# A selective-scan layer with an FP4 feed-forward: the first chunk's convolution moved behind the projection, the weight quantisation moved to GpSimd

## The diff under test

For the first chunk TensorE computes only x·W_in (`project`), into two banks per half of 515 columns. The four taps are applied afterwards: for half 0 by VectorE, for half 1 the first by ScalarE and three by VectorE. The tap-scaled weights, which the other chunks still use, are made on GpSimd. VectorE keeps the first four small steps of the weight quantisation; GpSimd does the normalising, the two roundings and the scaling, the latter ones between its products of the first chunk. Three more states of the first chunk go to VectorE's list. The first x is transferred first, W_in and the packed parameters are issued by ScalarE, and the rest of the earlier tokens has a semaphore of its own. The first rows of B stand ahead of half of a convolution, and several `AT_` places are moved.

```diff
-VEC_STATES = ((0, 3, 8, 12), (1, 3, 8, 11, 14))
-AT_TAPS = 0
+VEC_STATES = ((0, 2, 5, 7, 9, 12, 14), (1, 3, 7, 11, 14))
+AT_TAPS = (0, 3, 2, 3)
-AT_Z = 4
-AT_R = (4, 6)
-AT_BC = (6, 7)
+AT_Z = 3
+AT_R = (5, 6)
+AT_BC = (6, 5)
-AT_SILU = (8, 7)
-AT_DT = (11, 10)
-AT_HIGH = (11, 9)
-AT_MID = (12, 12)
+AT_SILU = (8, 6)
+AT_DT = (10, 10)
+AT_HIGH = (10, 10)
+AT_MID = (13, 12)
-AT_CLAMP = (6, 7)
-AT_SOFTPLUS = (7, 9)
+AT_CLAMP = (7, 7)
+AT_SOFTPLUS = (8, 8)
-AT_U = (11, 11)
+AT_U = (10, 13)
+AT_QUANT = (6, 7, 9, 13)
-WARM_UP = 9
+WARM_UP = 12
+WARM_FIR = 14
...
+fir_bank = [wide(kd_banks, 2), wide(kd_banks, 0)]
...
 # SyncE's transfers
-for half in range(NH):
+sp.dma_start(pre_t[:, 0:first], x_pre[:, 0:first]).then_inc(first_loaded, 16)
+for half in reversed(range(NH)):
     at = slice(half * P, (half + 1) * P)
-    sp.dma_start(w_in[:, at], w_in_d[:, at]).then_inc(conv_loaded[half], 16)
-    sp.dma_start(taps_bc[:, at, :], ...).then_inc(conv_loaded[half], 16)
-    if half == 0:
-        sp.dma_start(pre_t[:, 0:first], x_pre[:, 0:first]).then_inc(first_loaded, 16)
-        sp.dma_start(packed[:, :], pack).then_inc(loaded, 16)
+    sp.dma_start(taps_bc[:, at, :], ...).then_inc(taps_loaded[half], 16)
+    if half == 1:
+        sp.dma_start(pre_t[:, first:], x_pre[:, first:]).then_inc(pre_loaded, 16)
...
 # TensorE
+def project(half):
+    bank = fir_bank[half]
+    mm(bank[:, 0:T], w_in[:, half * P:(half + 1) * P], pre_t[:, 0:T], start=True, stop=True)
+    mm(bank[:, T:T + HALO], w_in[:, half * P:(half + 1) * P], pre_t[:, T:T + HALO],
+       start=True, stop=True).then_inc(projected, 1)
...
 for half in range(NH):
-    conv(0, half, 0, range(NTAP))
+    project(half)
+stay_warm(b_bank[0], WARM_FIR)
 r(0, 0)
 bc(0, 0)
 conv(1, 1, 0, range(NTAP))
-conv(1, 1, 1, range(NTAP))
 for s in range(N_BROW):
     row(0, s)
+conv(1, 1, 1, range(NTAP))
...
 # ScalarE
+act.dma_start(w_in[:, 0:DI], w_in_d[:, 0:DI]).then_inc(w_loaded, 16)
+act.dma_start(packed[:, :], pack).then_inc(loaded, 16)
+nc.scalar.preload_act_table_set("silu_and_others")
...
-silu_x(0, 0)
-act.wait_ge(wq, Q_ABS - 1)
-fn(q_m[:, 0:WCOLS], q_n[:, 0:WCOLS], ACT.Abs, scale=MAGIC).then_inc(wq, 1)
-silu_x(0, 1)
+first_tap(1)
+silu_first(0)
+silu_first(1)
+exp_tables()
+negative_a()
 nc.scalar.copy(pick_row[:, :], pick[0:ROWS, :]).then_inc(pick_ready, 1)
-exp_tables()
-log_exp(0)
+exp_of(0, 0)
+exp_of(0, 1)
+log_of(0, 0)
 act.wait_ge(bc_high, 1)
 nc.scalar.copy(bc_parts[2 * NS:4 * NS, tokens(0)], bc_rest[2 * NS:4 * NS, 0:LEN[0]]).then_inc(bc_mid, 1)
+log_of(0, 1)
+act.wait_ge(wq, WQ_ABS - 1)
+fn(q_m[:, 0:WCOLS], q_n[:, 0:WCOLS], ACT.Abs, scale=MAGIC).then_inc(wq, 1)
...
 # VectorE
-for half in range(NH):
-    vec.wait_ge(conv_loaded[half], 32)
-    at = slice(half * P, (half + 1) * P)
-    for tap in range(NTAP):
-        last = V.tensor_tensor(w_conv[:, tap, at], w_in[:, at], taps_bc[:, at, tap], ALU.mult)
-    last.then_inc(wc_ready, 1)
 vec.wait_ge(loaded, 16)
+for half in range(NH):
+    vec.wait_ge(projected, half + 1)
+    x = xc[:, half, tokens(0)]
+    for tap in range(NTAP):
+        moved = fir_bank[half][:, HALO - tap:HALO - tap + T]
+        by = fir_taps[:, half, tap:tap + 1]
+        if tap > 0:
+            vec.wait_ge(fir[half], tap)
+            V.scalar_tensor_tensor(x, moved, by, x, ALU.mult, ALU.add).then_inc(fir[half], 1)
+        elif half == 0:
+            V.tensor_scalar(x, moved, by, None, ALU.mult).then_inc(fir[half], 1)
-for step in range(1, QSTEPS + 1):
-    if step != Q_ABS:
-        quantise_weights(step)
+V.tensor_reduce(w_scale, weight_blocks(w_raw), AX_X, ALU.max, apply_absolute_value=True).then_inc(wq, 1)
+V.tensor_scalar(w_scale, w_scale, 1.0 / 6.0, 1e-12, ALU.mult, ALU.max).then_inc(wq, 1)
+V.reciprocal(w_inv, w_scale).then_inc(wq, 1)
+V.tensor_scalar(w_inv, w_inv, SHRINK, None, ALU.mult).then_inc(wq, 1)
...
 # GpSimd
+for half in reversed(range(NH)):
+    ...
+    for tap in range(NTAP):
+        last = G.tensor_tensor(w_conv[:, tap, at], w_in[:, at], taps_bc[:, at, tap], ALU.mult)
+    last.then_inc(wc_ready, 1)
+...
+normalise_weights()
 dt_times_x(0)
 for c in range(N_PRE):
     for s in range(NS):
         if not is_vec(c, s):
             weigh_u(c, s)
+        if (c, s) == (0, AT_QUANT[0]): least_magnitude()
+        if (c, s) == (0, AT_QUANT[1]): round_weights(7)
+        if (c, s) == (0, AT_QUANT[2]): round_weights(8)
+        if (c, s) == (0, AT_QUANT[3]): scale_weights()
         if s == AT_U[c]: dt_times_x(c + 1)
```

More of the change, by code:

```diff
@@ L55 @@
 Q_FIRST = tuple(lo * FI // QB for lo, _ in GROUPS)
-VEC_STATES = ((0, 3, 8, 12), (1, 3, 8, 11, 14))
-AT_TAPS = 0
+VEC_STATES = ((0, 2, 5, 7, 9, 12, 14), (1, 3, 7, 11, 14))
+AT_TAPS = (0, 3, 2, 3)
 AT_SEG_TAPS = 0
-AT_Z = 4
-AT_R = (4, 6)
-AT_BC = (6, 7)
+AT_Z = 3
+AT_R = (5, 6)
+AT_BC = (6, 5)
 AT_LESS = (9, 9)
 AT_LESS2 = (9, 11)
-AT_SILU = (8, 7)
-AT_DT = (11, 10)
-AT_HIGH = (11, 9)
-AT_MID = (12, 12)
+AT_SILU = (8, 6)
+AT_DT = (10, 10)
+AT_HIGH = (10, 10)
+AT_MID = (13, 12)
 AT_THIRD = (15, 13)
-AT_CLAMP = (6, 7)
-AT_SOFTPLUS = (7, 9)
+AT_CLAMP = (7, 7)
+AT_SOFTPLUS = (8, 8)
 AT_LAG = 10
-AT_U = (11, 11)
+AT_U = (10, 13)
 AT_ZERO = 8
+AT_QUANT = (6, 7, 9, 13)
+WQ_STEPS = 10
+WQ_ABS = 6
 AT_TURN = 14
@@ L102 @@
 LAG = 2
-WARM_UP = 9
-WARM_HEAD = 20
+WARM_UP = 12
+WARM_FIR = 14
 WARM_X = (16, 0, 0, 0)
@@ L112 @@
 PACK = {}
-for _name, _width in (("conv_b", NH), ("dt_bias", NH), ("D", NH), ("valid", N_PRE_T // T), ("A_log", NH * NS),
+for _name, _width in (("conv_b", NH), ("taps", NH * NTAP), ("dt_bias", NH), ("D", NH), ("valid", N_PRE_T // T), ("A_log", NH * NS),
                       ("W_x", NH * (2 * NS + 1)), ("eye", P), ("pick", 2 * NS)):
@@ L175, in mamba_ffn_program @@
         conv_bias, dt_b, d_skip, valid, ident, pick = (param(n) for n in ("conv_b", "dt_bias", "D", "valid", "eye", "pick"))
-        a_log, w_x = param("A_log", NH), param("W_x", NH)
+        a_log, w_x, fir_taps = param("A_log", NH), param("W_x", NH), param("taps", NH)
         w_in = sb("w_in", [P, 2 * DI])
@@ L295, in mamba_ffn_program @@
         turn_h_at = [banks[0][:, 0:FP] for banks in first_banks]
-        conv_loaded = [sem(f"conv_loaded{half}") for half in range(NH)]
+        w_loaded = sem("w_loaded")
+        taps_loaded = [sem(f"taps_loaded{half}") for half in range(NH)]
+        pre_loaded = sem("pre_loaded")
         first_loaded = sem("first_loaded")
@@ L312, in mamba_ffn_program @@
         w_kept = sem("w_kept")
+        projected = sem("projected")
+        fir = [sem(f"fir{half}") for half in range(NH)]
         conv_done = [sem(f"conv_done{half}") for half in range(NH)]
@@ L380, in _ @@
             first = T + HALO
-            for half in range(NH):
+            sp.dma_start(pre_t[:, 0:first], x_pre[:, 0:first]).then_inc(first_loaded, 16)
+            for half in reversed(range(NH)):
                 at = slice(half * P, (half + 1) * P)
-                sp.dma_start(w_in[:, at], w_in_d[:, at]).then_inc(conv_loaded[half], 16)
-                sp.dma_start(taps_bc[:, at, :], taps[:, at, :].broadcast_to([P, P, NTAP])).then_inc(conv_loaded[half], 16)
-                if half == 0:
-                    sp.dma_start(pre_t[:, 0:first], x_pre[:, 0:first]).then_inc(first_loaded, 16)
-                    sp.dma_start(packed[:, :], pack).then_inc(loaded, 16)
+                sp.dma_start(taps_bc[:, at, :], taps[:, at, :].broadcast_to([P, P, NTAP])).then_inc(taps_loaded[half], 16)
+                if half == 1:
+                    sp.dma_start(pre_t[:, first:], x_pre[:, first:]).then_inc(pre_loaded, 16)
             sp.dma_start(w_raw[:, :], w_ffn).then_inc(ffn_loaded, 16)
             sp.dma_start(w_out[:, :, :], w_out_d).then_inc(ffn_loaded, 16)
-            sp.dma_start(pre_t[:, first:], x_pre[:, first:]).then_inc(x_loaded, 16)
             sp.dma_start(seg_t[:, :], x_seg).then_inc(x_loaded, 16)
@@ L406, in conv @@
                 if piece == 0 and taps[0] == 0:
-                    if c == 0:
-                        pe.wait_ge(wc_ready, half + 1)
                     if c == 1 and half == 0:
@@ L411, in conv @@
                         pe.wait_ge(bc_ready, 1)
+                        pe.wait_ge(wc_ready, NH)
                     if c == 1 and half == 1:
-                        pe.wait_ge(x_loaded, 48)
-                        pe.wait_ge(wc_ready, NH)
+                        pe.wait_ge(pre_loaded, 16)
+                        pe.wait_ge(wc_ready, 1)
+                        pe.wait_ge(fir[0], NTAP)
                     if c == SEG:
+                        pe.wait_ge(x_loaded, 32)
                         pe.wait_ge(lag_ready, N_PRE * NH)
@@ L446, in bc @@
                     pe.wait_ge(w_valid_ready, 1)
+                pe.wait_ge(xc_ready, (c + 1) * NH)
                 for half in range(NH):
@@ L503, in turn_weights @@
             def turn_weights(n):
-                pe.wait_ge(wq, QSTEPS)
+                pe.wait_ge(wq, WQ_STEPS)
                 if n == 0:
@@ L518, in _ @@
```

(132 more changed lines are left out.)

1 line of the change is left out of this document (removed).

## The program it belongs to

```python
def mamba(x):                               # x: (2, 2048, 128)
    x_branch, z = jnp.split(x @ W_in, 2, axis=-1)          # 256 channels each
    xc = silu(causal_depthwise_conv4(x_branch, conv_w) + conv_b)
    ssm = xc @ W_x                                          # B (16), C (16), dt (1)
    dt = softplus(ssm[..., -1:] + dt_bias)
    h = h * exp(dt * A) + (dt * xc)[:, :, None] * B         # scan over tokens, 16 states
    y = (einsum('bds,bs->bd', h, C) + xc * D_param) * silu(z)
    return y @ W_out

def fp4_quant_dequant(x):                   # blocks of 16 along the last dimension
    scale = max(max|x| / 6, 1e-12)
    return nearest(x / scale, {0, .5, 1, 1.5, 2, 3, 4, 6}) * scale

x = layernorm(x + mamba(x))
x = layernorm(x + fp4_ffn(x))               # gate, up (352 x 128), down (128 x 352)
```

## Where the time went without the edit

| what | us |
|---|---|
| time, median of 3 runs (216.15 to 216.76) | 216.7 |
| the profiled execution's own time | 215.7 |
| its span on the slowest core | 213.9 |
| VectorE busy | 179.5 (84%) |
| TensorE busy | 147.8 (69%) |
| GpSimd busy | 144.0 (67%) |
| ScalarE busy | 128.0 (60%) |

### Profiler output for the unedited kernel

The page is one execution under the profiler, slowest core; times in us unless marked ns, Lnnn a source line. Parts: engine busy times, 40 slices in busy tenths (PEclk is TensorE's granted clock), DMA queues, the critical chain, the costliest instruction groups (busy, mean ns, idle before and its releaser), DMA issues.

```text
span 213.9 us, 1684 instructions; the slowest of 8 cores (209.2 to 213.9 us)
## 1 busy us (share of the span) xinstructions
PE 147.8 (69%) x386; PEld 57.8 (27%) x386; DVE 179.5 (84%) x326; ACT 128.0 (60%) x185; POOL 144.0 (67%) x104
## 2 busy tenths in 40 slices
PE   7398977795932397746413459579788599888682
PEld 2242332230100042211000123123323142634571
DVE  0388979708999999969799899799999999679962
ACT  2325589796499865991897922648368166045332
POOL 1000169968479999999599930999999899150024
PEclk9999999969675569997855555757999999999967
DMA  5940000000000000000000000000000000000001
GB/s 93 293 164 0 0 0 2 0 5 0 0 0 0 0 0 0 2 0 2 0 0 0 0 0 0 0 0 3 2 0 0 0 0 0 0 2 0 5 0 49
DMA packets 2698, 3.31 MB, mean 15 GB/s; under 512 B 256, under 2 KB 1920, under 8 KB 2688
## 3 DMA queue, kind: packets, MB, share of 16 engines
q1 hardware_dynamic: 2688, 3.20, 5.3%
HBM read 2.94 MB, written 0.26 MB: 15 GB/s over the span
## 4 chain that ended last, share of the span: by engine, by line
POOL 27%; issue 23%; PE 22%; DVE 16%; ACT 8%; DMA 3%; POOLq 0%; SPq 0%; DVEq 0%; ACTq 0%
POOL weight L1171 17%; PE kd_banks L423 9%; POOL dt L1179 5%; PE kd_banks L449 4%; DVE lag L1020 3%; PE kd_banks L439 3%; ACT weight L733 3%; DMA taps_bc<-in_taps 3%; DVE weight L988 2%; ACT bc_parts L709 2%; DVE kd_banks L1004 1%; POOL rstd L1197 1%; ACT xc L697 1%; DVE row_banks L970 1%; PE row_banks L499 1%
## 5 line engine op out<-in xcount | busy, mean ns | idle before, releaser
L733 ACT ACTIVATE weight<-lag,a_neg 128x512 f32<-128x512 f32 (+1 forms) x64 | 54.5, 924 | 8.1 <-DVE weight L988 5.5
L1171 POOL TENSOR_TENSOR weight<-weight,u 128x1024 f32<-128x1024 f32 x22 | 51.0, 2356 | 2.7 <-ACT weight L733 2.7
L988 DVE SCALAR_TENSOR_TENSOR weight<-weight,row_banks 128x512 f32<-128x512 f32 (+1 forms) x54 | 46.2, 899 | 3.9 <-POOL weight L1171 2.5
L499 PE MATMUL row_banks<-bc_parts,pick_row 96*128 96x512 bf16 x48 | 19.9, 489 | 36.3 <-DVE weight L988 33.8
L1179 POOL TENSOR_TENSOR dt<-lag,xc 128x512 f32<-128x512 f32 x31 | 38.2, 1287 | 0.0
L587 PE MATMUL kd_banks<-dt,packed 128*128 128x512 f32 x64 | 34.1, 659 | 0.9 <-POOL dt L1179 0.5
L1166 POOL TENSOR_TENSOR weight<-weight,u 128x1024 f32<-128x1024 f32 x12 | 27.8, 2350 | 5.3 <-ACT weight L733 5.3
L1020 DVE TENSOR_TENSOR_SCAN lag<-weight,h,kd_banks 128x512 f32<-128x512 f32 x24 | 29.3, 1262 | 0.1
L1158 POOL TENSOR_TENSOR u<-dt,xc 128x1024 f32<-128x1024 f32 (+1 forms) x3 | 9.3, 3088 | 27.6 <-DVE dt L939 27.6
L423 PE MATMUL kd_banks<-pre_t,w_conv 128*128 128x512 f32 x48 | 24.2, 651 | 3.3 <-DVE w_conv L1079 3.3
L572 PE MATMUL row_banks<-bc_parts,pick_row 96*128 96x512 bf16 x32 | 12.1, 445 | 11.8 <-ACT xc L794 6.8
(11 more groups left out here) (130 smaller groups left out, 239.3 us busy)
## 6 DMA issues: line engine op xcount, KB each, us to landing
gate<-in_w_ffn SPq DMA_DIRECT2D x1, 560.0 KB, 6.7
taps_bc<-in_taps SPq DMA_DIRECT2D x2, 256.0 KB, 6.4
pre_t<-in_x_pre SPq DMA_DIRECT2D x1, 512.0 KB, 7.4
pre_t<-in_x_pre SPq DMA_DIRECT2D x1, 257.5 KB, 6.2
seg_t<-in_x_seg SPq DMA_DIRECT2D x1, 257.5 KB, 7.2
x_res<-in_x_rows SPq DMA_DIRECT2D x1, 256.0 KB, 8.1
out<-out_rows SPq DMA_DIRECT2D x4, 64.0 KB, 1.6
packed<-in_pack SPq DMA_DIRECT2D x1, 133.5 KB, 6.9
```

The lines of the kernel that those rows point to most:

```text
L499: last = mm(piece_of(row_bank(c, s), piece), pick_row[:, s:s + 1].broadcast_to([ROWS, P]), bc_parts[:, tokens(c, piece)], start=True, stop ...
L733: fn(weight_at(c, s, half), lag[:, half, tokens(c)], ACT.Exp, scale=a_neg[:, half, s:s + 1]).then_inc(w_ready, 1)
L988: V.scalar_tensor_tensor(w, w, 1.0, by, ALU.mult, ALU.mult, accum_out=acc[:, c, half, s:s + 1]).then_inc(acc_done, 1)
L1171: G.tensor_tensor(w, w, u[:, half, tokens(c)], ALU.mult).then_inc(z_weighted, 1)
```

## A guess before measuring

The prediction took the kernel to be bound, where the change acts, by the chain to the first chunk's dt, not by an engine. 216.7 - 4.6 (head) + 0.5 (interleaving) = 212.6 us, 8 in 10 between 210.0 and 215.6 us.

## On the chip

Run time went down by 1.3%.

The changed kernel took 213.65 us (median of 4 runs, 212.78 to 214.33) where the kernel before took 216.68 us: a ratio of 0.987, with a 95% interval from 0.983 to 0.991. It is 3.0 us faster; 212.6 us was forecast. In some executions the cores of one die run at a lower granted clock and take longer, and the ratios leave these out; without them the median of the run with the convolution put back would be 217.56 instead of 217.57 us, and that of the run with the weights quantised on VectorE 216.28 instead of 216.43 us.

A forecast was written before the change was run, and what follows sets the result against it.

The forecast's parts named there:

- The head, forecast 4.6 us earlier: First chunk's chain to dt: with projection and taps, the second SiLU starts near 13.6 us instead of 18.20, 4.6 us earlier.
- the 0.70 that was reckoned: First chunk's head: VectorE applies seven taps at about 0.70 us each, from about 8.5 us to 13.5 us.
- the 13.6 us that were forecast: First chunk's head: start of the SiLU after the taps, near 13.6 us where it started at 18.20.
- The quantisation leaves the head for good: Head: VectorE keeps only the reduction and small steps, some 2.5 us beside TensorE's dt and B, C products.
- What the rest costs, forecast 0.5 us: First chunk's 36.5 us stretch: VectorE and GpSimd still fit at 33 us each; 0.5 us charged for worse interleaving.
- the sum: Whole kernel: 216.7 - 4.6 + 0.5 = 212.6 us, the head's gain less the interleaving charge.
- The three extra drives on VectorE, counted only as a load: First chunk: VectorE takes three more drives, at most 1.4 us each, 4.2 us.
- The way to a slower kernel: First chunk: GpSimd's quantisation steps and VectorE's extra drives wait for one another, stretch grows 5.5 us, 217.6 us; slower 0.11.
- The second chunk "just starts earlier": Second chunk, GpSimd busy 55.62 of 58.30 us: keeps its eleven GpSimd states and just starts earlier, as does all behind it.

## Afterwards

### Why the prediction was right, and what it mis-sized

The change made the kernel 3.0 us faster (216.68 to 213.65 us; 212.6 us was forecast). The main cause is the shorter head: the first chunk's convolution no longer needs 16 matmul passes on tap-scaled weights, but two main passes a half and taps on VectorE and ScalarE. With only that convolution put back, the kernel took 217.57 us, 3.9 us more than the changed one and no less than the kernel before (a part of it is that run's own: it has to wait for the taps, which land later in the new order of transfers, and its SiLU stands 1.1 us behind that of the kernel before). The rest of the change earns nothing by itself, but the gain doesn't survive without it.

- **The head, forecast 4.6 us earlier: right, in part by luck.** The second SiLU of the first chunk starts 4.5 us earlier on average over the cores (13.07 against 17.56 us), and the clamp of dt, the first step of softplus behind it, 4.6 us. The taps took 0.76 us each instead of the 0.70 that was reckoned, but began at 7.7 us instead of 8.5, on seven of eight cores when the packed parameters had landed. So the SiLU came 0.5 us before the 13.6 us that were forecast; and the 18.20 us before, against which these were set, were the slowest core's and 0.6 us above the mean. The two differences offset each other.
- **The quantisation leaves the head for good: right, and it has to.** It was forecast that VectorE's remaining small steps don't delay the clamp. With all seven VectorE steps back between taps and clamp, the clamp started at 22.04 us instead of 16.41, and the kernel took 216.43 us: the taps' lead was gone before anything used it.
- **What the rest costs, forecast 0.5 us: mis-sized.** This is the term of the sum that was too small. The busy times of VectorE and GpSimd, with their extra work, were added up over the whole first chunk and found to fit into its 36.5 us, at 33 us each. But all of VectorE's idle time lay in the chunk's first part, where it waits at the end for TensorE's product for the second chunk's dt; in the second part it had none (17.80 of 17.80 us before). From the first drive to the sum of the second chunk's first drive state 47.0 us now pass instead of 44.5 (means over the cores), so 2.5 us were given back where 0.5 was charged, and 1.3 us net of what the second chunk won. 2.0 of the 2.5 us lie in that first part, 20.4 us instead of 18.4, although VectorE is idle there for 5.5 us, and 0.5 us in the second. What made TensorE's way longer there is not shown. The traces have two things that would: at the first drive 13 of its 32 passes for the second chunk's convolution are done, where it was 16, and its mean granted clock in that part is 0.89 instead of 0.94. No run separates the two.
- **How the sum comes out.** In means over the cores, the clamp is 4.6 us earlier and the first drive 5.1 us; 2.5 us are lost in the first chunk, and 1.2 us won in the second, so the state before the segment comes 3.8 us earlier, and the end, too (a mean span of 208.5 instead of 212.3 us). The slowest core's span, which the time follows, fell by 3.1 us (213.9 to 210.8 us).
- **The three extra drives on VectorE, counted only as a load: they also relieve GpSimd.** With the state lists and all places as before, taps and quantisation kept, GpSimd was busy 37.00 of 37.00 us late in the first chunk on one core, and the kernel took 216.59 us: no gain left. With most of the quantising cut, going from seven drive states to four at the places that were made for seven cost 3.8 us (213.53 to 217.36 us). The list and the places weren't tried apart, so what each is worth stays open.
- **The way to a slower kernel, quantising steps and drives waiting for each other: not there.** Cutting three of GpSimd's quantising steps, 8.1 us, out of the first chunk left the kernel at 213.53 us, within the noise of the changed one.
- **The second chunk "just starts earlier": not quite.** Its first drive state is summed only 2.6 us earlier than before, but the state before the segment is reached 3.8 us earlier (means over the cores). The second chunk's own list, with state 7 for state 8, and its moved places gave 1.2 us back; in all six kernels that have them this stretch took 51.7 to 52.2 us, and 53.3 and 53.5 us in the two that don't, the kernel before and the run with all lists and places put back.
- **What the sum left out.** It took the way from the SiLU on to last as before. But dt's product, 1.95 us on six cores, took 3.16 and 3.55 us on two, where the granted clock was 0.50 (1.2 GHz) after TensorE had been idle for 2 to 3 us before it. With ten more idle products in that gap it took 1.95 us on all cores, and the kernel took 211.77 us; the traces don't show that the one led to the other, as the state before the segment comes no earlier. Also, from clamp to first decay 6.7 us passed instead of 5.6: the last step of splitting B and C now stands in front of the running sum. It isn't lost, since B's rows are ready sooner for it, and from first decay to first drive it is 1.2 us instead of 2.9. That order wasn't tried by itself.

### What to carry to other kernels

Taking work off the chain at the start pays only if nothing moves in behind it: price the engine that now ends last, with all that stands in its queue ahead of the next chain step. When work is moved to another engine, the balance of the stage it lands in has to be moved with it, and two busy sums that fit a stage don't show that they interleave: ask in which part of the stage the idle time lies, and what it waits for. An engine's extra operations are not only a cost, if they take work off another engine for which it waits.

### What the runs showed of the hardware that was not expected

A one-operand GpSimd instruction was not cheaper than a two-operand one. GpSimd's groups in the changed kernel (busy us, mean ns of one):

```profile
L1231 POOL TENSOR_TENSOR q_n<-q_m,q_n 128x1120 f32<-128x1120 f32 x2 | 5.1, 2552 | 0.1
...
L1226 POOL TENSOR_SCALAR q_m<-q_m 128x1120 f32<-128x1120 f32 x1 | 3.0, 3038 | 0.0
L1236 POOL TENSOR_TENSOR hid<-q_n,q_scale 128x1120 f32<-128x1120 f32 x1 | 2.1, 2103 | 0.0
```

Over the same 1,120 columns the maximum with a constant took 3.04 us, the difference of two tensors 2.55 us, and the product with a scale that is repeated over 16 columns 2.10 us. The Trainium skill (GPSIMD Engine Reference, Engine selection) says of one-input operations on GpSimd that they run at roughly line rate; this trace doesn't bear that out, and the measurement decides. The same section of the Trainium skill says that two-input ones are about twice as slow there as on VectorE, and with this the trace agrees: a product of 1,024 columns took 2.36 us on GpSimd, and a drive of the same size 1.23 us on VectorE.

TensorE's granted clock fell after much the same gap on some cores of one execution and not on others, and not after the longest. The changed kernel's product for dt on core 2, and then on core 1:

```profile
14.37 3.55 PE L455 MATMUL kd_banks<-xc,packed 128*128 128x512 f32 x4 [2.24 <-ACT xc L727]
```

```profile
14.11 1.95 PE L455 MATMUL kd_banks<-xc,packed 128*128 128x512 f32 x4 [2.84 <-ACT xc L727]
```

After 2.24 us of idle time the granted clock was 0.50 (1.2 GHz) from 14.5 to 17.5 us on core 2, and after 2.84 us it was 1.00 (2.4 GHz) in the same stretch on core 1. What decides between them no run here shows.
